# Regrouping the small work around a cross-attention: where an operand split, a squared ReLU and two normalisations stand in their queues

## The chip, the cores and the metric

The kernel runs on one core of a Trainium2 chip. The metric is device time in microseconds (us): the median of three runs of the kernel before is 1214.94 us (1213.47 to 1216.7).

## The reference

There are 8 batch elements. Each goes through a grouped cross-attention of 256 queries over 1601 context rows (32 query heads, 8 key/value heads, head size 8), then a residual and a layer norm, and then one RWKV-like block, whose last part is the feed-forward step in which the square of a ReLU stands:

```python
q = hidden_state @ Wq + bq; k = ctx @ Wk + bk; v = ctx @ Wv + bv
attn = softmax(q k^T / sqrt(8) + mask); out = (attn @ v) @ Wo + bo
x = layernorm(out + hidden_state) * gamma + beta
...
s = a + w_t[..., :, None] * s          # scan over 256 tokens, per head 8 x 8
...
rr = jax.nn.sigmoid(xr2 @ Wfr.T)
kk = jnp.square(jax.nn.relu(xk2 @ Wfk.T))
return x1 + rr * (kk @ Wfv.T)
```

## The kernel before, in words

Each engine runs one instruction list in program order; semaphores tie the lists together. The kernel goes through turns it = 0 to 9. In turn `it` five batch elements are at work, each in another stage: f = it+2 (its K, V and Q projection), a = it+1 (its K and Q are stored, stacked and loaded back), b = it (its attention: scores, exp, weighing), c = it-1 (output projection, first layer norm, token mixing, state scan), d = it-2 (feed-forward and output). Turns 0 to 7 hold an attention; turns 8 and 9 only drain c and d. A turn has 52 steps. In each step TensorE (PE) scores two tiles (`score_tile`), ScalarE (ACT) takes the exp of both (`exp_tile`), and PE weighs them with V (`weigh`). The matmuls of the other elements are hung on steps by hand (`score_rows` and `side` of the PE program); ACT has its own `side(step, c, d)`, run after the two exps of a step.

K and Q go into the scores as three bf16 parts. GpSimd (POOL) makes the parts: `split_q` is four instructions on 128x512, `split_k` four on 64x1601 (`split_k_high` the first, `split_k_mid` the next two, `split_k_low` the last). The parts are stored by SyncE's DMA queue (`store_q_parts`, `store_k_parts`), and `load_stacks(a, 0)` brings them back at step 26 of the turn in which a is next to be attended.

POOL's list in a turn is: `copy_v(b, 1)`, `add_bo(c)` (L535: adds a bias row to `x_rows`, which SyncE loads at step 0), `root(c, 0)` and `root(c, 1)` (L527 and L530: the inverse square root of two layer norms, for which VectorE (DVE) waits), `mixed`, `first_state`, `read_out(c)`, `copy_v(a, 0)`, then for f `split_k_high`, `root(c, 2)`, `split_k_mid`, a wait for DVE's `xk2_ready`, `split_q`, `split_k_low`.

DVE's list at the head of a turn is: `keep_output(c, 3)` (L1218), `relu_square(d)` (L1314, L1315), `norm_output(c, 3)` (L1225, L1232), the copy of the turned attention (L1366), `keep_v(a, 0)`, `see_mask(a, 0)`, the sum x0 (L1374), its moments, the wait for `root(c, 0)`, three instructions on x0 (L1251, L1378, L1379), `keep_v(a, 1)` (L1161, L1162), the moments again, `write_out(d)` (L1320, L1324), the wait for `root(c, 1)`, xn (L1251), and then the four reduces of the sub-rounds (L1171).

PE's sub-rounds of b stand at steps 9 to 12 (`B_ROUNDS`). The first waits for `ff_used(d)`, which L1320 of `write_out` signals, and for `keep_v(a, 1)`; each later one waits for the reduce of the round ahead of it:

```python
                pe.wait_ge(sub_reduced[g].sem, sub_reduced[g].at(n, r))
...
                    if r == 0:
                        if d is not None:
                            pe.wait_ge(ff_used.sem, ff_used.at(d))
```

In the middle of the turn DVE runs eight `state_pass` (L1284, then the scan L1291). `norm_output(b, 0)` must come before PE's product with Wr at step 24, `norm_output(b, 1)` before PE's K/V projection of f at step 30. A score tile waits for the exp of the tile two ahead of it, as the scores have two PSUM buffers.

Of the kernel before, what the change touches and what calls it, by code (L numbers as in the profile page):

```python
# [92 lines left out]
def build(nc, dram, out):  # L93
    ctx = ExitStack()
    with ctx:
# [160 lines left out]
        kk_ready, rr_ready = (sig(n) for n in ("kk_ready", "rr_ready"))  # L256
# [50 lines left out]
        def _(sp):  # L307
# [87 lines left out]
            def all_turns(lo, general):  # L395
# [19 lines left out]
                for it in range(lo, hi + 2):  # L415
                    f, a, b, c, d = elements(it, lo)
                    for step in range(STEPS):
                        if general and b is not None:
                            chunk_masks(b, step)
                        if step == 0:  # L420
                            if b is not None:
                                load_stacks(b, 1)
                            if c is not None:
                                load_x_rows(c)
                        if step == (8 if it == lo else 4) and a is not None:
                            if it == lo and not general:
                                load_mask(a)
                            store_q_parts(a)
                            store_k_parts(a)
                        if step == 12 and d is not None and it <= hi:  # L430
                            store_out(d)
                        if general and step == 13 and b is not None:
                            full_masks(b, 1)
                        if step == 16 and b is not None:
                            shift_to_dram(b, 1)
                            shift_to_stack(b, 1)
                        if step == 18 and c is not None:
                            spread_v(c)
                        if step == 20 and f is not None:
                            if not general:  # L440
                                sp.wait_ge(mask_seen.sem, mask_seen.at(a))
                            sp.wait_ge(kv_proj.sem, kv_proj.at(a))
                            sp.wait_ge(q_proj.sem, q_proj.at(a))
                            load_ctx(f)
                            load_x_t(f)
                        if step == 26 and a is not None:
                            load_stacks(a, 0)
                        if general and step == 35 and a is not None:
                            full_masks(a, 0)
                        if step == 38 and a is not None:  # L450
                            shift_to_dram(a, 0)
                            shift_to_stack(a, 0)
                        if step == 44 and f is not None and not general:
                            load_mask(f)
# [22 lines left out]
        def _(pool):  # L477
# [18 lines left out]
            def split_k_high(a):  # L496
# [3 lines left out]

            def split_k_mid(a):
# [4 lines left out]

            def split_k_low(a):
# [69 lines left out]
            def all_turns(lo):  # L577
# [3 lines left out]
                for it in range(lo, hi + 2):  # L581
# [7 lines left out]
                    if it == lo and a is not None:  # L589
                        split_q(a)  # L590
                        split_k_high(a)
                        split_k_mid(a)
                        split_k_low(a)
# [14 lines left out]
                    if f is not None:  # L608
                        split_k_high(f)
                    if c is not None:  # L610
                        root(c, 2)
                    if f is not None:
                        split_k_mid(f)
                        if c is not None:
                            pool.wait_ge(xk2_ready.sem, xk2_ready.at(c))
                        split_q(f)
                        split_k_low(f)
# [23 lines left out]
        def _(act):  # L641
# [23 lines left out]
            def side(step, c, d):  # L665
                if d is not None:
                    if step == 0:
# [49 lines left out]
        def _(pe):  # L717
# [130 lines left out]
            def score_rows(step, it, lo, general):  # L848

                f, a, b, c, d = elements(it, lo)  # L850
                if a is not None:
# [4 lines left out]
                    elif step == (8 if it == lo else 7):  # L856
                        if d is not None:
                            pe.wait_ge(kk_ready.sem, kk_ready.at(d))
# [34 lines left out]
            def side(step, it, lo, general):  # L893
                f, a, b, c, d = elements(it, lo)
                if d is not None and step == 0:
                    pe.wait_ge(xk2_ready.sem, xk2_ready.at(d))
                    product(wsq["Wfk"], xk2, 7, kk_done)
# [85 lines left out]
                if d is not None:  # L983
                    if step == 6:
# [40 lines left out]
                if c is not None:  # L1025
                    if step == 14:
# [3 lines left out]
                        elif d is not None:  # L1030
                            pe.wait_ge(kk_ready.sem, kk_ready.at(d))
# [95 lines left out]
        def _(dve):  # L1127
# [184 lines left out]
            def relu_square(d):  # L1312
                dve.wait_ge(kk_done.sem, kk_done.at(d))
                link(nc.vector.tensor_scalar(kk_relu[:, :, :], halves(7), 0.0, None, ALU.max))  # L1314
                nc.vector.tensor_tensor(kk_c[:, :, :], halves(7), kk_relu[:, :, :], ALU.mult).then_inc(kk_ready.sem, 1)  # L1315

# [10 lines left out]
            def all_turns(lo, general):  # L1327
# [20 lines left out]
                for it in range(lo, lo + B + 2):  # L1348
# [12 lines left out]
                    if d is not None:  # L1361
                        relu_square(d)
                    if c is not None:
# [45 lines left out]
                    if c is not None:  # L1409
# [13 lines left out]
                        mix_of(c, 4)  # L1423
                    if b is not None:
                        norm_output(b, 0, 6)
                    if c is not None:
                        state_pass(c, 1)
# [14 lines left out]
                    if b is not None:  # L1442
                        norm_output(b, 1, 5)
                    if c is not None:
# [3 lines left out]
                        state_pass(c, 5)  # L1448
                        dve.wait_ge(v_ready.sem, v_ready.at(c))
# [128 lines left out]
```

## Time and profile before

| what | value |
|---|---|
| time, median of 3 runs | 1214.94 us |
| the profiled execution's own time | 1214.94 us |
| its span, first to last instruction | 1213.1 us |
| PE busy | 1043.7 us (86%) |
| ACT busy | 859.8 us (71%) |
| DVE busy | 631.0 us (52%) |
| POOL busy | 300.4 us (25%) |
| mean granted TensorE clock | 0.948 of full speed |

The span is divided into turns: `x_rows` of turns 1 to 7 is issued by SyncE at 196.35, 323.47, 453.77, 584.06, 714.37, 844.65 and 973.79 us, which is the last thing ahead of a turn's first score tiles. Turns with all five elements are 130.3 us apart. A busy share is an average over a turn; whether a piece of work costs time is read from who waits at its end.

### The profile page before, as it was taken

What the parts mean: (1) busy time and instruction counts of PE and PEld (TensorE: products, weight loads), DVE (VectorE), ACT (ScalarE), POOL (GpSimd) and SP (SyncE); (2) the same over time, 40 slices, a digit from 0 to 9 for tenths busy, and PEclk for the clock granted to TensorE, in tenths of its full rate; (3) what the DMA queues carried; (4) which work ended last, traced back from release to release, by engine and by line L of the source; (5) the groups of instructions that cost most, each with busy time, mean ns of one, the idle gap of its engine ahead of it and who ended that gap; (6) DMA issues with size and microseconds to landing.
All of it is one profiled execution on the core that took longest, in us unless ns stands there. A gap on an engine that the chain in (4) does not pass through costs nothing.

```text
span 1213.1 us, 18191 instructions
## 1 busy us (share of the span) xinstructions
PE 1043.7 (86%) x7100; PEld 376.7 (31%) x7100; DVE 631.0 (52%) x1129; ACT 859.8 (71%) x937; POOL 300.4 (25%) x349
## 2 busy tenths in 40 slices
PE   3059999999999999999999999999998899886664
PEld 1012222332334233333333233323332233323312
DVE  5324032575474656484557546565647344734464
ACT  1127988888878888778888878888787987892010
POOL 6204024041402332231314141224123011400130
PEclk9559999999999999999999999999999999998766
DMA  5643414181317224441427141803352023200310
GB/s 178 164 98 109 111 57 102 19 157 36 85 56 136 34 67 106 64 105 56 109 34 144 57 82 39 161 9 87 87 74 32 2 52 46 35 1 10 50 21 11
DMA packets 65565, 87.47 MB, mean 72 GB/s; under 512 B 8208, under 2 KB 48192, under 8 KB 65472
## 3 DMA queue, kind: packets, MB, share of 16 engines
q1 hardware_dynamic: 63536, 82.91, 31.7%
q0 software_dynamic: 1936, 3.32, 1.0%
q8 instruction: 58, 0.95, 0.3%
q14 instruction: 35, 0.29, 0.1%
HBM read 50.74 MB, written 18.62 MB: 57 GB/s over the span
## 4 chain that ended last, share of the span: by engine, by line
PE 44%; ACT 17%; DVE 14%; issue 12%; DMA 6%; SPq 3%; POOL 2%; POOLq 0%; DVEq 0%; ACTq 0%
PE psum L719 44%; ACT probs L663 15%; DMA vs<-v_c 5%; DVE row_max L1171 3%; DVE vs L1284 2%; DVE vs L1291 2%; SPq L371 2%; POOL vs L557 1%; DVE k_stack L1512 1%; ACT L663 1%; ACT L695 1%; POOL xm L540 1%; DVE xa L1258 1%; SPq L330 1%; POOL vs L548 1%
## 5 line engine op out<-in xcount | busy, mean ns | idle before, releaser
L663 ACT ACTIVATE probs<-psum 128x1024 f32<-128x1024 f32 (+1 forms) x832 | 799.0, 1022 | 219.2 <-PE psum L719 217.6
L719 PE MATMUL psum<-probs,v_aug 128*9 128x512 f32 (+1 forms) x3328 | 415.2, 597 | 0.1
L719 PE MATMUL psum<-q_stack,k_stack 64*128 64x512 bf16 (+1 forms) x1664 | 291.1, 388 | 48.4 <-ACT probs L663 37.0
L719 PEld LDWEIGHTS psum<-q_stack,k_stack 64*128 64x128 bf16 (+1 forms) x1664 | 71.7, 94 | 415.5 <-ACT probs L663 351.5
L557 POOL TENSOR_TENSOR vs<-r_c,vs 128x512 f32<-128x512 f32 x64 | 86.1, 1356 | 103.0 <-DVE tmp L1438 57.5
L719 PEld LDWEIGHTS psum<-probs,v_aug 128*9 128x9 f32 (+1 forms) x3328 | 61.7, 89 | 157.5 <-issue 145.4
L1171 DVE TENSOR_REDUCE row_max<-psum 128x8 f32<-128x1024 f32 x64 | 78.1, 1220 | 45.2 <-PE psum L719 44.7
L1291 DVE TENSOR_TENSOR_SCAN vs<-w_c,vs 128x514 f32<-128x514 f32 x64 | 89.3, 1395 | 21.7 <-POOL vs L548 19.9
L540 POOL TENSOR_TENSOR xm<-tmp,xa 128x512 f32<-128x512 f32 x40 | 43.0, 1090 | 207.8 <-DVE tmp L1278 207.8
L1218 DVE COPY o_raw<-psum 128x512 f32<-128x512 f32 x32 | 22.1, 690 | 96.8 <-PE psum L719 96.7
L719 PE MATMUL psum<-k_stack,q_stack 48*128 48x128 bf16 x512 | 26.5, 223 | 46.1 <-DMA q_stack<-q_stacked 29.8
L527 POOL TENSOR_TENSOR rstd<-moments,eps 128x2 f32<-128x2 f32 x24 | 4.7, 195 | 246.7 <-DVE moments L1244 246.7
L1278 DVE SCALAR_TENSOR_TENSOR tmp<-psum,chan,sx 128x256 f32<-128x256 f32 x80 | 33.4, 473 | 49.8 <-PE psum L719 49.8
L1284 DVE TENSOR_TENSOR vs<-k_c,vs 128x512 f32<-128x512 f32 x64 | 58.6, 916 | 0.3
L719 PE MATMUL psum<-ctx_t,w_kv 128*128 128x400 f32 (+1 forms) x128 | 50.1, 528 | 0.7 <-ACT kv L646 0.7
L499 POOL CAST k_parts<-kv 64x1601 bf16<-64x1601 f32 x7 | 10.6, 1519 | 129.3 <-DVE kv L1149 129.3
L1149 DVE TENSOR_SCALAR kv<-psum,b_kv 128x400 f32<-128x400 f32 (+1 forms) x28 | 17.6, 630 | 39.5 <-PE psum L719 39.5
L719 PEld LDWEIGHTS psum<-k_stack,q_stack 48*128 48x128 bf16 x512 | 18.2, 96 | 62.0 <-issue 58.3
L1486 DVE RECIPROCAL xm<-xm 128x512 f32<-128x512 f32 x8 | 26.8, 3347 | 7.1 <-ACT xm L695 7.1
L719 PEld LDWEIGHTS psum<-ctx_t,w_kv 128*128 128x128 f32 x128 | 23.3, 195 | 20.2 <-issue 6.5
L1166 DVE TENSOR_REDUCE mask_max<-ctx_t 128x1 f32<-128x1601 f32 x16 | 28.8, 1810 | 0.0
L1140 DVE TENSOR_SCALAR q<-psum,chan 128x256 f32<-128x256 f32 x16 | 7.0, 480 | 40.1 <-PE psum L719 24.5
(175 smaller groups left out, 1072.1 us busy)
## 6 DMA issues: line engine op xcount, KB each, us to landing
vs<-v_c SPq DMA_DIRECT2D x64, 257.0 KB, 7.6
ctx_t<-in_mask SPq DMA_DIRECT2D x8, 1601.0 KB, 6.5
k_stacked<-k_parts SPq DMA_DIRECT2D x48, 200.1 KB
k_stack<-k_stacked SPq DMA_DIRECT2D x32, 300.2 KB, 6.7
ctx_t<-in_ctx_t SPq DMA_DIRECT2D x24, 400.0 KB, 6.4
q_stacked<-q_parts SPq DMA_DIRECT2D x96, 64.0 KB, 2.5
q_stack<-q_stacked SPq DMA_DIRECT2D x32, 192.0 KB, 7.2
ctx_t<-in_ctx_t SPq DMA_DIRECT2D x8, 401.0 KB, 6.3
```

The costliest lines, as they stand in the source:

```text
L371: sp.dma_start(vs[:, j, :, :].rearrange("p e l -> p (e l)"), src.broadcast_to([16, HD, EC * (L + 1)]))\
L540: nc.gpsimd.tensor_tensor(xm[MIX_ORDER[n]][:, :, :], tmp[n % 2][:, :, :], xa[:, :, 1:L + 1], ALU.add)\
L557: nc.gpsimd.tensor_tensor(vs[:, j, :, 0:L], r_c[:, :, :], vs[:, j, :, 0:L], ALU.mult)\
L663: nc.scalar.activation(probs[turn_step % NP][t][0:w, :, :], ps[t][0:w, :, :], ACT.Exp).then_inc(exped.sem, 1)
L719: return nc.tensor.matmul(dst, lhsT, rhs, start=start, stop=stop)
L1166: nc.vector.tensor_reduce(mask_max[:, a, lc:lc + 1], ctx_t[:, lc, :], AX.X, ALU.max, apply_absolute_value=True).then_inc(mask_seen.sem, 1)
L1171: nc.vector.tensor_reduce(row_max[:, 8 * r:8 * r + 8], psum[:, 6:8, :].rearrange("p a (u k) -> p (a u) k", k=P), AX.X, ALU.max)\
L1218: nc.vector.tensor_copy(o_raw[:, :], po).then_inc(o_kept.sem, 1)
L1278: last = nc.vector.scalar_tensor_tensor(tmp[n % 2][:, e, :], halves(at)[:, e, :], vec(f"s{f}", e), sx[:, e, :], ALU.add, ALU.mult)
L1284: nc.vector.tensor_tensor(vs[:, j, :, 1:L + 1], k_c[:, :, :], vs[:, j, :, 1:L + 1], ALU.mult)\
L1291: nc.vector.tensor_tensor_scan(flat, w_c[:, :, :].rearrange("p e l -> p (e l)"), flat, 0.0, ALU.mult, ALU.add)\
L1486: link(nc.vector.reciprocal(std_o[:, :, :], std_o[:, :, :]))
```

## The change

Four things are moved; no arithmetic is added or dropped.

1. POOL's two splits no longer run for f at the end of a turn, but for the same element (then called a) in the next turn, whole and one after the other, between `add_bo(c)` and `root(c, 0)`.
2. `relu_square(d)` goes from DVE to ACT, as a Relu and a Square in `side` at step 2. PE's transposes into PSUM bank 7 wait for the first of the two (`kk_relued`), the product with Wfv for the second.
3. In PE's `side` at step 0 the product with Wfk comes behind `turn_output(c, 3)` in place of ahead of it.
4. On DVE `norm_output(b, 0)` comes behind `state_pass(c, 1)`, and `norm_output(b, 1)` behind `g_c` and `state_pass(c, 5)`.

SyncE's stores of the parts stand at step 8 in place of 4 in the order of the list; nothing stands between these two places.

```diff
-                        if step == (8 if it == lo else 4) and a is not None:
+                        if step == 8 and a is not None:
...
                     if c is not None:
                         add_bo(c)
-                    if it == lo and a is not None:
+                    if a is not None:
                         split_q(a)
-                        split_k_high(a)
-                        split_k_mid(a)
-                        split_k_low(a)
+                        split_k(a)
                     if c is not None:
                         root(c, 0)
                         root(c, 1)
...
-                    if f is not None:
-                        split_k_high(f)
                     if c is not None:
                         root(c, 2)
-                    if f is not None:
-                        split_k_mid(f)
-                        if c is not None:
-                            pool.wait_ge(xk2_ready.sem, xk2_ready.at(c))
-                        split_q(f)
-                        split_k_low(f)
...
             def side(step, c, d):
                 if d is not None:
+                    if step == 2:
+                        act.wait_ge(kk_done.sem, kk_done.at(d))
+                        nc.scalar.activation(kk_relu[:, :, :], halves(7), ACT.Relu).then_inc(kk_relued.sem, 1)
+                        act.wait_ge(kk_relued.sem, kk_relued.at(d))
+                        nc.scalar.activation(kk_c[:, :, :], kk_relu[:, :, :], ACT.Square).then_inc(kk_ready.sem, 1)
...
-                if d is not None and step == 0:
-                    pe.wait_ge(xk2_ready.sem, xk2_ready.at(d))
-                    product(wsq["Wfk"], xk2, 7, kk_done)
...
                 if d is not None:
-                    if step == 6:
+                    if step == 0:
+                        pe.wait_ge(xk2_ready.sem, xk2_ready.at(d))
+                        product(wsq["Wfk"], xk2, 7, kk_done)
+                    elif step == 6:
...
-            def relu_square(d):
-                dve.wait_ge(kk_done.sem, kk_done.at(d))
-                link(nc.vector.tensor_scalar(kk_relu[:, :, :], halves(7), 0.0, None, ALU.max))
-                nc.vector.tensor_tensor(kk_c[:, :, :], halves(7), kk_relu[:, :, :], ALU.mult).then_inc(kk_ready.sem, 1)
...
                         mix_of(c, 4)
+                        state_pass(c, 1)
                     if b is not None:
                         norm_output(b, 0, 6)
                     if c is not None:
-                        state_pass(c, 1)
                         state_pass(c, 2)
...
                         state_pass(c, 4)
-                    if b is not None:
-                        norm_output(b, 1, 5)
-                    if c is not None:
                         dve.wait_ge(gt_ready.sem, gt_ready.at(c))
...
                         state_pass(c, 5)
+                    if b is not None:
+                        norm_output(b, 1, 5)
+                    if c is not None:
```

## Rows read from the trace of the kernel before

**Rows 1.** Busy time by engine in one whole turn (x instructions), clock, DMA.

```profile
454.00:584.00 130.00, 124.96 (x887) 45.45 (x883) 76.19 (x139) 106.60 (x116) 35.18 (x36) 1.00 0.38 80
```

**Rows 2.** POOL busy in the three stretches that hold one element's splits.

```profile
560.30:562.00 1.70, 1.52 (x1) 1.00 0.75 166
572.88:577.70 4.82, 4.71 (x3) 1.00 0.00 0
582.20:588.92 6.72, 6.45 (x5) 1.00 0.95 148
```

**Rows 3.** Timeline, POOL's add_bo and root, turns 1, 2, 4, 7: start, us.

```profile
203.48 1.27 POOL L535 TENSOR_TENSOR x_rows<-x_rows,rows 128x512 f32<-128x512 f32 x1 [3.74 <-DMA x_rows<-in_x]
211.12 0.20 POOL L527 TENSOR_TENSOR rstd<-moments,eps 128x2 f32<-128x2 f32 x1 [6.37 <-DVE moments L1244]
...
330.63 1.28 POOL L535 TENSOR_TENSOR x_rows<-x_rows,rows 128x512 f32<-128x512 f32 x1 [1.64 <-DMA x_rows<-in_x]
340.53 0.19 POOL L527 TENSOR_TENSOR rstd<-moments,eps 128x2 f32<-128x2 f32 x1 [8.62 <-DVE moments L1244]
...
591.64 1.28 POOL L535 TENSOR_TENSOR x_rows<-x_rows,rows 128x512 f32<-128x512 f32 x1 [2.06 <-DMA x_rows<-in_x]
601.12 0.20 POOL L527 TENSOR_TENSOR rstd<-moments,eps 128x2 f32<-128x2 f32 x1 [8.20 <-DVE moments L1244]
...
981.42 1.27 POOL L535 TENSOR_TENSOR x_rows<-x_rows,rows 128x512 f32<-128x512 f32 x1 [4.43 <-DMA x_rows<-in_x]
```

**Rows 4.** Timeline, DVE, head of turn 4, and one row of turn 1.

```profile
215.13 0.43 DVE L1161 COPY v_st<-psum 128x256 f32<-128x256 f32 x1 [0.72 <-PE psum L740]
...
589.74 0.69 DVE L1315 TENSOR_TENSOR xm<-psum,tmp 128x512 f32<-128x512 f32 x1
...
603.70 0.69 DVE L1379 TENSOR_TENSOR x<-x,rows 128x512 f32<-128x512 f32 x1
606.02 0.42 DVE L1161 COPY v_st<-psum 128x256 f32<-128x256 f32 x1 [1.62 <-PE psum L740]
...
609.61 1.23 DVE L1171 TENSOR_REDUCE row_max<-psum 128x8 f32<-128x1024 f32 x1
```

**Rows 5.** Timeline, PE, head of turn 4: a score tile, sub-rounds 0 and 1.

```profile
593.98 0.39 PE L719 MATMUL psum<-q_stack,k_stack 64*128 64x512 bf16 x2 [0.47 <-ACT probs L663]
...
609.18 0.39 PE L719 MATMUL psum<-k_stack,q_stack 48*128 48x128 bf16 x8
...
611.03 0.39 PE L719 MATMUL psum<-k_stack,q_stack 48*128 48x128 bf16 x8
```

**Rows 6.** SyncE's issue of x_rows, turns 4 and 7.

```profile
584.06 0.47 SPq L362 DMA_DIRECT2D x_rows<-in_x  x1
...
973.79 0.47 SPq L362 DMA_DIRECT2D x_rows<-in_x  x1
```

**Rows 7.** Groups by line, ACT: count, busy us, mean ns.

```profile
L663 ACT ACT_TABLE_LOAD x7 | 9.0, 1283 | 0.1
...
L692 ACT ACTIVATE xm<-xm 128x512 f32<-128x512 f32 x8 | 5.0, 619 | 21.6 <-DVE xm L1477 21.6
```

**Rows 8.** Timeline, middle of turn 4, DVE and PE's product with Wr.

```profile
645.08 0.48 DVE L1232 TENSOR_TENSOR attn<-psum,r_den 128x32 f32<-128x32 f32 x4
...
646.64 1.23 DVE L1291 TENSOR_TENSOR_SCAN vs<-w_c,vs 128x514 f32<-128x514 f32 x1
...
647.50 1.99 PE L719 MATMUL psum<-xm,w_Wr 128*128 128x256 f32 x8
```

**Rows 9.** Middle of turn 4: a state pass and the sub-round of a.

```profile
659.85 1.62 DVE L1284 TENSOR_TENSOR vs<-k_c,vs 128x512 f32<-128x512 f32 x1
...
667.61 0.40 PE L719 MATMUL psum<-k_stack,q_stack 48*128 48x128 bf16 x8 [0.86 <-DVE row_max L1171]
```

**Rows 10.** A stop of PE in turn 0 (timeline), and the clock after it (windows).

```profile
109.73 0.44 PE L719 MATMUL psum<-k_stack,q_stack 48*128 48x128 bf16 x8 [1.90 <-DVE row_max L1171]
...
109.00:112.00 3.00, 2.27 (x18) 0.47 (x18) 1.81 (x2) 1.02 (x1) 2.86 (x3) 0.66 0.43 109
```

More of the change, by code:

```diff
@@ L255, in build @@
         kk_done, rr_done, ff_done = (sig(n, 2) for n in ("kk_done", "rr_done", "ff_done"))
-        kk_ready, rr_ready = (sig(n) for n in ("kk_ready", "rr_ready"))
+        kk_relued, kk_ready, rr_ready = (sig(n) for n in ("kk_relued", "kk_ready", "rr_ready"))
         ff_used, out_ready, out_stored = sig("ff_used"), sig("out_ready"), sig("out_stored", 16)
@@ L494, in copy_v, with split_k @@
                   .then_inc(v_copied[g].sem, 1)
-            def split_k_high(a):
+            def split_k(a):
                 pool.wait_ge(kv_biased.sem, kv_biased.at(a))
@@ L499, in split_k_high @@
                 nc.gpsimd.tensor_copy(k_parts[:, 0, :], kv32[0:64, :]).then_inc(k_high.sem, 1)
-            def split_k_mid(a):
                 pool.wait_ge(k_high.sem, k_high.at(a))
@@ L505, in split_k_mid @@
                 nc.gpsimd.tensor_copy(k_parts[:, 1, :], k_rest[:, :]).then_inc(k_mid.sem, 1)
-            def split_k_low(a):
                 pool.wait_ge(k_mid.sem, k_mid.at(a))
@@ L857, in score_rows @@
                         if d is not None:
-                            pe.wait_ge(kk_ready.sem, kk_ready.at(d))
+                            pe.wait_ge(kk_relued.sem, kk_relued.at(d))
                         elif it > lo:
@@ L1030, in side @@
                         elif d is not None:
-                            pe.wait_ge(kk_ready.sem, kk_ready.at(d))
+                            pe.wait_ge(kk_relued.sem, kk_relued.at(d))
                         mixes(c, [(2, 5), (1, 7)])
@@ L1360, in all_turns @@
                         keep_output(c, 3)
-                    if d is not None:
-                        relu_square(d)
-                    if c is not None:
                         norm_output(c, 3, 5)
@@ L1441, in all_turns @@
                         state_pass(c, 4)
-                    if b is not None:
-                        norm_output(b, 1, 5)
-                    if c is not None:
                         dve.wait_ge(gt_ready.sem, gt_ready.at(c))
```

## The prediction

> **What bounds the kernel now.** I read the busy line first, then the windows turn by turn, then the timelines of one whole turn on every engine (turn 4, 584 to 714 us). In a whole turn of 130 us PE is busy 124.96 us at full clock, ACT 106.6, DVE 76.2, POOL 35.2 [rows 1]. So PE's list is nearly gapless, and whatever makes PE stop for a microsecond is paid almost in full; the reader should look for what PE waits for, not for who is busy. DVE and POOL have idle time in plenty, but in chains: most of it is waiting for PE. The question for each moved piece is therefore what PE stands behind at that place.
>
> At the head of a turn the chain is: `x_rows` lands, POOL adds the bias, DVE makes moments, POOL's `root(c, 0)` answers, DVE finishes x0, then `keep_v`, moments, `write_out`, xn, and then the reduces for which PE's sub-rounds wait. In turn 4 the last xn ends where the first reduce starts, at 609.61; that reduce ends at 610.84 and PE's sub-round 1 starts at 611.03 [rows 4, 5]. The slack of PE against this chain is under 0.2 us; I take 0.15.
>
> **The splits on POOL.** The parts of one element take 1.52 + 4.71 + 6.45 = 12.7 us [rows 2], with the gaps between eight dependent instructions about 13.0. Before, 11.2 us of it ran at the end of a turn while POOL had nothing else, and the rest in a gap too. After, all of it stands between `add_bo` and `root(c, 0)`. `add_bo` can't start before `x_rows` lands, so in turn 4 POOL is free for the root at 591.64 + 1.28 + 13.0 = 605.9, where it was wanted at 601.12: 4.8 late [rows 3]. The same subtraction gives 6.6 late in turn 1 (203.48 + 1.27 + 13.0 against 211.12), 4.4 in turn 2 [rows 3], and 6.0, 4.7 and 5.0 in turns 3, 5 and 6, which repeat the pattern. Only turns 1 to 6 have both an element a and an element c: six turns. Idle POOL time between `add_bo` and the root was 8.2 us in turn 4 [rows 3]; that is the cover, and the splits exceed it.
>
> What is late next: DVE's three instructions on x0 ended at 604.39, and then DVE stood 1.62 us until PE had turned V [rows 4]. That wait disappears into the delay. So in turns 2 to 6 each lateness shrinks by 1.62 and by PE's 0.15; in turn 1 by 0.72 [rows 4] and 0.15. Sum for turns 2 to 6: 4.4 + 6.0 + 4.8 + 4.7 + 5.0 = 24.9, less 8.9, is 16.0. Turn 1: 6.6 - 0.9 = 5.7.
>
> Does `x_rows` land at another time once the 12 stores of the Q parts are no longer issued right behind it? Turn 7 has no such stores in the kernel before: issue 973.79, use 981.42, 7.6 us; turn 4 has them: 584.06 to 591.64, 7.6 us [rows 3, 6]. So no; I keep a gain of 1.5 us a turn as an outer bound. The stores themselves move 10 us or more later, but are wanted only at step 26, some 60 us into the turn; the waits in front of them on SyncE's queue hold up only the store of the output and the shift, at steps 12 and 16. At the end of the turn POOL's absence lets DVE's xn go faster, but PE turned it there without waiting: nothing.
>
> **Relu and Square on ACT.** The nearest row is the Square of `d_sq`, 128x512, 0.62 us [rows 7], so two make 1.25. They stand behind the exp of step 2, where ACT already runs without a gap and PE waits 0.47 us for it [rows 5]: there is no cover, and PE's next tile is 1.25 later. PE's transposes of `turn_output(c, 3)` lose the product that covered DVE's copy: 0.35 more. Together 1.6 us. In turns 2 to 6 this lies inside the delay above, since PE then waits anyway at step 9; a turn pays the later of the two, not both. Only turn 7, with an element d and no splits, pays 1.6. DVE gets rid of two instructions of 0.69 [rows 4], but in a stretch in which it waits. Turn 8 has no attention to cover anything, and there those 1.4 us of DVE came ahead of the normalisation; the product with Wfk (as long as Wr's, 1.99 [rows 8]) comes into their place partly. I take -0.8 for turns 8 and 9, bounds -1.5 and 0.
>
> In the trace a Square ran between exps without a table load, while Sqrt had one on each side, 1.28 us apiece [rows 7]; a Relu on ACT does not occur. The Trainium skill ("ScalarE: Activation LUTs", section "Table sets: the hidden batching unit") puts relu into the exp set, which would cost nothing; the same page's "Rules for kernel authors" says to use VectorE for relu, which speaks against this move. By the first rule the term stays 1.25 us.
>
> **The normalisations on DVE.** `norm_output(b, 0)` ended at 645.56, and PE's product with Wr, which needs it, started at 647.50: 1.94 of slack. The state pass that now comes first took from there to 647.87, 2.3 us [rows 8]: 0.4 late, perhaps 0.7 with contention or 0 without. `norm_output(b, 1)` moves by 3 us towards PE's projection of f. But behind that PE waited 0.86 us for DVE's reduce [rows 9], and DVE's own total there is unchanged, so this delay is largely swallowed. I take 0.5 a turn, bounds 0 and 1.1, in the seven turns 1 to 7: +3.5, bounds 0 and 8.
>
> **The clock.** In turn 0 PE once stood 1.90 us, and in the 3 us window around and behind it the mean granted clock was 0.66, which is two thirds of it at the lower of the two levels [rows 10]: half speed over 2 us costs 1.0 us there, up to 1.7 with what may lie beyond the window. Turn 1 now has stops of some 5.7 us together; I take +1.7 for it and none elsewhere, since in turns 2 to 6 the delay is broken up (1.6 at steps 2 to 5, about 0.9 and 0.7 at the first two sub-rounds). Outer bound: such a fall in each of six turns, +10.
>
> **Sum.** 16.0 + 5.7 + 1.6 + 3.5 + 1.7 - 0.8 = 27.7 us. The profiled execution took 1214.94 us, of which 1213.1 is the span, and it equals the median of the three runs: 1242.6, say 1243.
>
> **The rivals.**
> - *The splits are stretched by DVE* (1270). POOL and DVE slow each other: a state pass's product that has 0.69 us alone took 1.62 beside POOL [rows 9]. If the splits, now beside DVE's busiest stretch, took a third longer, each of six turns would pay 4.5 more: +27. Against it: in 593 to 606 DVE reads PSUM or one SBUF tensor at a time. The Trainium skill ("GPSIMD Engine Reference", section "Key points") names just two-input and two-port VectorE instructions as those that contend; by that rule, with which the slow product agrees, the stretch is small.
> - *A smaller loss* (1227). `x_rows` lands 1.5 us earlier without the stores, the middle costs nothing, and PE, after its stop, finds the exps done and saves its next waits on ACT (0.47 in [rows 5]): 27.7 - 9 - 3.5 - 3.
> - *Relu needs a table of its own*. Two loads of 1.28 [rows 7] beside each Relu would be +2.6 in turn 7 and, beyond PE's remaining wait of 1.6, +1 in five turns, +2.6 at the drain: about 1253.
> - *The lateness is hidden, and the change gains* (1208). This is decided at one place: whether the splits fit between `add_bo` and the root. Below 8.2 us they would, and DVE's lighter head and an xn without POOL beside it would be left, at most 1 us in each of seven turns. For it speaks only that PE's trace shows no wait for POOL's root itself; against it 13.0 against 8.2.
> - *The change does nothing measurable*: it would need the same cover. The order of SyncE's list is in fact unchanged, but POOL's is not.
>
> **How the numbers follow.** Forecast as worked out 0.70; stretched splits or repeated clock falls 0.10; smaller loss 0.10; table loads 0.04; hidden with a gain 0.03; no change 0.03. The range takes in the bounds of the terms: low 27.7 - 9 - 3.5 - 3 = 12, so 1227; high with the middle's 8, four or five falls of the clock and 1 us more on the splits a turn, +19: 1262. Both ends leave out about 2 in 10. Under 0.3% (3.6 us) a change of this kernel can't be told from none. Slower 0.94, same 0.03, faster 0.03.
>
> **What the changed profile would show.** POOL: L535, then eight split instructions without a pause, then the root, its rows saying that it waited for nothing. DVE's x (L1251) waiting 4 to 6 us longer for POOL's rstd in turns 1 to 6, and not in turn 7. PE waiting for DVE's row_max or `ff_used` at steps 9 and 10. Turns 3 to 5 some 133.5 to 135 us apart, where they were 130.3. ACT: two instructions of 0.6 us behind the sixth exp, no new table load. PE waiting up to 0.7 us ahead of Wr. The forecast is wrong if the root is not late by 4 to 6 us, if PE's list had more slack behind step 12 than I read, or if the clock falls in every turn.

## The result, and the profile after

The changed kernel takes 1242.8 us (median of 4 runs, 1239.51 to 1243.42), the kernel before 1214.97 in the same comparison (4 runs): a ratio of 1.0234, 95% interval 1.0219 to 1.025. It is slower by 27.8 us. The profiled execution took 1244.15 us with a span of 1242.3, which is 29.2 longer than the span before; the steps below are added up to these 29.2.

The way to read the loss is to take the same PE instruction in both traces and follow its shift. At SyncE's issue of `x_rows`, the start of a turn, the shift is -1.1 us in turn 1, then +5.7, +9.2, +12.8, +16.0, +19.7 and, in turn 7, +27.2; the end stands at +29.2. So nearly all of it comes turn by turn.

The cause is on POOL's timeline, head of turn 4 (start, us, engine, line, operation, tiles; in brackets the idle time before it and who ended it):

```profile
604.00 1.28 POOL L531 TENSOR_TENSOR x_rows<-x_rows,rows 128x512 f32<-128x512 f32 x1 [4.00 <-DMA x_rows<-in_x]
605.22 0.62 POOL L510 CAST q_parts<-q 128x512 bf16<-128x512 f32 x1
...
608.93 1.51 POOL L499 CAST k_parts<-kv 64x1601 bf16<-64x1601 f32 x1
610.52 3.22 POOL L501 TENSOR_TENSOR k_rest<-kv,k_parts 64x1601 f32<-64x1601 f32 x1
613.81 1.51 POOL L503 CAST k_parts<-k_rest 64x1601 bf16<-64x1601 f32 x1
615.40 3.01 POOL L505 TENSOR_TENSOR k_parts<-k_rest,k_parts 64x1601 bf16<-64x1601 f32 x1
618.37 0.19 POOL L523 TENSOR_TENSOR rstd<-moments,eps 128x2 f32<-128x2 f32 x1
```

Before, the root stood 9.5 us behind the start of `add_bo` and had idled 8.20 [rows 3]; now it stands 14.4 behind it and has waited for nothing. 605.22 to 618.41 is 13.2 us for the eight split instructions. DVE waits 4.15 us for it where it waited 1.17, and DVE's own moments came 1.5 us later than before, so the root is 4.5 us late against the turn's start. DVE's timeline, same place:

```profile
619.45 0.73 DVE L1242 TENSOR_SCALAR x<-x,moments,rstd 128x256 f32<-128x256 f32 x2 [4.15 <-POOL rstd L526]
...
621.68 0.42 DVE L1152 COPY v_st<-psum 128x256 f32<-128x256 f32 x1
...
624.54 0.73 DVE L1242 TENSOR_SCALAR xn<-x,moments,rstd 128x256 f32<-128x256 f32 x2
625.19 1.22 DVE L1162 TENSOR_REDUCE row_max<-psum 128x8 f32<-128x1024 f32 x1
```

The wait of 1.62 us that `v_st` had [rows 4] is gone: it was swallowed. Over the whole kernel, one row of the list of waits in each trace (who waited for whom: us in total, times, longest), first before, then after:

```profile
DVE x L1251 <- POOL rstd L530: 9.3, 8, 1.2
```

```profile
DVE x L1242 <- POOL rstd L526: 29.4, 8, 8.5
```

In turns 2 to 6 PE pays in small pieces. Its timeline in turn 4, from the reordered `turn_output` to the second sub-round, which answers to [rows 5]:

```profile
600.17 0.63 PE L802 MATMUL psum<-ident,o_raw 128*128 128x128 f32 x4 [0.37 <-DVE o_raw L1209]
...
607.33 0.39 PE L710 MATMUL psum<-q_stack,k_stack 64*128 64x512 bf16 x2 [1.02 <-ACT probs L649]
608.24 0.39 PE L710 MATMUL psum<-q_stack,k_stack 64*128 64x512 bf16 x2 [0.52 <-ACT probs L649]
...
623.95 0.40 PE L710 MATMUL psum<-k_stack,q_stack 48*128 48x128 bf16 x8 [0.34 <-DVE xm L1306]
...
626.55 0.40 PE L710 MATMUL psum<-k_stack,q_stack 48*128 48x128 bf16 x8 [0.68 <-DVE row_max L1162]
```

The two waits on `probs` come from the two new instructions of ACT, here on its timeline; no table load stands ahead of either:

```profile
605.11 0.59 ACT L655 ACTIVATE tmp<-psum 128x512 f32<-128x512 f32 x1
605.73 0.63 ACT L657 ACTIVATE xm<-tmp 128x512 f32<-128x512 f32 x1
```

In turn 1, which has no element d and so no Relu, PE pays mostly in one piece:

```profile
221.24 0.61 PE L710 MATMUL psum<-k_stack,q_stack 48*128 48x128 bf16 x8 [3.89 <-DVE v_st L1153]
```

The second thing to read is the granted clock, with the windows of the stretches in which it was low. Columns: stretch, its length, PE, PEld, DVE, ACT and POOL busy (instructions), the mean granted clock, the DMA share, GB/s. First after:

```profile
221.50:224.90 3.40, 3.14 (x20) 0.42 (x14) 2.20 (x8) 1.24 (x2) 0.89 (x2) 0.54 0.49 178
955.30:958.80 3.50, 3.50 (x24) 0.68 (x16) 0.59 (x1) 0.44 (x1) 0.00 (x0) 0.54 0.02 5
975.80:982.70 6.90, 6.40 (x28) 1.18 (x28) 3.68 (x5) 4.80 (x6) 0.00 (x0) 0.52 0.01 2
1013.40:1016.80 3.40, 3.40 (x21) 0.40 (x13) 0.00 (x0) 0.88 (x2) 0.00 (x0) 0.54 0.00 0
1108.90:1112.40 3.50, 3.50 (x18) 0.38 (x20) 2.94 (x5) 2.26 (x3) 0.00 (x0) 0.54 0.00 0
```

Two more, at 340.9 and 876.8 us, are all but hidden: with them the heads of turns 2 and 6 cost 3.1 and 3.3 us, while those of turns 3 to 5, which have none, cost 3.0, 2.8 and 3.2. The kernel before had one in turn 0 (so had the one after), none in turns 1 to 7, and then several in the drain, of which this is the first:

```profile
1107.10:1113.90 6.80, 6.49 (x16) 5.07 (x16) 1.94 (x7) 0.00 (x0) 0.68 (x2) 0.53 0.00 0
```

### The profile page after: what moved, and what is told of

The parts are those of the page before. It is cut to its first block, busy times and chain, and to the rows that moved or that the text cites. A ratio compares the mean times of both kernels' runs of the same rounds, so it can differ in the third digit from the quotient of the medians.

```text
span 1242.3 us, 18191 instructions
## 1 busy us (share of the span) xinstructions
PE 1050.1 (85%) x7100; PEld 374.4 (30%) x7100; DVE 615.0 (50%) x1113; ACT 870.0 (70%) x953; POOL 305.6 (25%) x349
## 4 chain that ended last, share of the span: by engine, by line
PE 35%; issue 20%; DVE 14%; ACT 13%; POOL 8%; DMA 6%; SPq 3%; POOLq 0%; DVEq 0%; ACTq 0%
PE psum L710 35%; ACT probs L649 10%; DMA vs<-v_c 5%; DVE row_max L1162 3%; DVE vs L1282 2%; SPq L371 2%; POOL k_rest L501 1%; POOL k_parts L505 1%; DVE vs L1275 1%; POOL xm L536 1%; DVE k_stack L1495 1%; POOL vs L553 1%; ACT L649 1%; ACT L686 1%; DVE xa L1249 1%
## 5 line engine op out<-in xcount | busy, mean ns | idle before, releaser
L710 PE MATMUL psum<-probs,v_aug 128*9 128x512 f32 (+1 forms) x3328 | 423.8, 608 | 0.1
L1282 DVE TENSOR_TENSOR_SCAN vs<-w_c,vs 128x514 f32<-128x514 f32 x64 | 101.8, 1591 | 21.7 <-POOL vs L544 19.9
L536 POOL TENSOR_TENSOR xm<-tmp,xa 128x512 f32<-128x512 f32 x40 | 45.6, 1156 | 206.3 <-DVE tmp L1269 206.3
L488 POOL COPY v_aug<-v_st 128x384 f32<-128x384 f32 x16 | 8.1, 505 | 161.7 <-PE psum L710 160.0
L1275 DVE TENSOR_TENSOR vs<-k_c,vs 128x512 f32<-128x512 f32 x64 | 47.0, 735 | 0.3
```

The lines of the kernel that those rows point to most:

```text
L536: nc.gpsimd.tensor_tensor(xm[MIX_ORDER[n]][:, :, :], tmp[n % 2][:, :, :], xa[:, :, 1:L + 1], ALU.add)\
L710: return nc.tensor.matmul(dst, lhsT, rhs, start=start, stop=stop)
L1275: nc.vector.tensor_tensor(vs[:, j, :, 1:L + 1], k_c[:, :, :], vs[:, j, :, 1:L + 1], ALU.mult)\
L1282: nc.vector.tensor_tensor_scan(flat, w_c[:, :, :].rearrange("p e l -> p (e l)"), flat, 0.0, ALU.mult, ALU.add)\
```

## The experiments

All are compared with the kernel before, which had medians of 1215.04, 1214.6 and 1214.85 us in the three sets of runs. In every diff the lines are those of the kernel before unless it says otherwise.

**1. The splits alone.**

```diff
-                    if it == lo and a is not None:
+                    if a is not None:
                         split_q(a)
                         split_k_high(a)
                         split_k_mid(a)
                         split_k_low(a)
                     if c is not None:
                         root(c, 0)
...
-                        split_k_high(f)
...
-                        split_k_mid(f)
-                        split_q(f)
-                        split_k_low(f)
```

> The kernel before with the splits alone moved between add_bo and root(c, 0); the squared ReLU, the product with Wfk and the normalisations stay. Theory (the chain behind the root sets the head of a turn): heads of turns 1 to 6 cost about what they do in the changed kernel, 6.3 us in turn 1 and about 3.1 in each of turns 2 to 6, since there the ReLU lies inside the same delay: +22 us, with falls of the clock up to +27, so 1237 to 1242. In turn 4 PE's second sub-round is 3 us later against the turn's start, and PE is not late at all before step 9. Rival (costs add up: the ReLU and the normalisations carry half of the loss): 1228 or less.

Measured 1240.38 us, ratio 1.0215 (1.0183 to 1.0246): the splits carry nearly all of the loss. Its heads cost 6.1 us in turn 1 and 3.1, 4.9, 3.0, 3.3 and 3.7 in turns 2 to 6, and up to the product with Wfv nothing is lost. PE stops in one piece in each of them; behind the two longest stops, 3.42 us in turn 1 and 3.49 in turn 3, the clock fell, behind the others (2.1 to 2.7 us) it didn't. PE's timeline in turn 3:

```profile
490.96 0.40 PE L711 MATMUL psum<-k_stack,q_stack 48*128 48x128 bf16 x8 [3.49 <-DVE xm L1312]
...
491.58 1.89 PE L711 MATMUL psum<-probs,v_aug 128*9 128x512 f32 x8
```

At full clock these eight take 1.04 us. In the changed kernel the lateness reaches PE in pieces of at most 1.02 us, as the rows of turn 4 above show, and turn 3's head costs 3.0.

**2. Everything but the splits.** The diff of the change without its parts on POOL and on the stores.

```diff
+                        nc.scalar.activation(kk_relu[:, :, :], halves(7), ACT.Relu).then_inc(kk_relued.sem, 1)
...
+                        nc.scalar.activation(kk_c[:, :, :], kk_relu[:, :, :], ACT.Square).then_inc(kk_ready.sem, 1)
...
-                    if d is not None:
-                        relu_square(d)
...
+                        state_pass(c, 1)
```

> The changed kernel with POOL's splits left where they were before (end of the turn, for f). Theory: without the late root nothing covers the ReLU on ACT and the uncovered copy ahead of turn_output, so 1.5 us in each of turns 2 to 7, 0.5 a turn for the normalisations, about -1 at the drain: +9 to +12 us, so 1224 to 1227. Rival (the pieces add up to the whole, ReLU and order 0.5 a turn as little else is late): 1219 to 1221.

Measured 1230.75 us, ratio 1.0133 (1.011 to 1.0157): +15.7, more than the 9 to 12 expected. 25.3 from the splits and 15.7 from the rest make 41.0, and the whole change costs 27.8: in turns 2 to 6 PE waits for one lateness or the other. The excess over the expectation is mainly the clock's: in the trace the heads with a fall behind the Relu (turns 2, 4 and 6) cost 3.1 us, turn 3's without one 1.5. Experiments 3 and 4 take it apart.

**3. Relu and Square on ACT, with the new order of the product with Wfk; and 4. without it.** Here is the part that both share, and the order that only the first has:

```diff
+                    if step == 2:
+                        act.wait_ge(kk_done.sem, kk_done.at(d))
+                        nc.scalar.activation(kk_relu[:, :, :], halves(7), ACT.Relu).then_inc(kk_relued.sem, 1)
+                        act.wait_ge(kk_relued.sem, kk_relued.at(d))
+                        nc.scalar.activation(kk_c[:, :, :], kk_relu[:, :, :], ACT.Square).then_inc(kk_ready.sem, 1)
...
-                if d is not None and step == 0:
-                    pe.wait_ge(xk2_ready.sem, xk2_ready.at(d))
-                    product(wsq["Wfk"], xk2, 7, kk_done)
```

> The kernel before with the squared ReLU on ACT and the product with Wfk behind turn_output, nothing else. Theory: with no late root to cover them they cost 1.6 us in each of turns 2 to 7, less about 1 to 4 at the drain: +6 to +9, so 1221 to 1224; the remaining 3 to 5 us of all_but_splits are the normalisations and falls of the clock. Rival (the cost of all_but_splits, +15.7, is this part alone): 1229 to 1231.

> As relu_and_order, but the product with Wfk stays ahead of turn_output, where it covers DVE's copy of the output. Theory: 0.35 us a turn less than relu_and_order, 1.25 in each of turns 2 to 7: +6 to +7.5, so 1221 to 1222. Rival (DVE's lighter head makes up for ACT): 1215 or less.

Measured 1227.52 us, ratio 1.0102 (1.0086 to 1.0118), with the order, and 1229.35, 1.0116 (1.0098 to 1.0135), without it. The intervals overlap, so the order's 0.35 us can't be told by the times; the traces show it: PE waits 0.37 ahead of `turn_output` with it, and not at all without it. Both are dearer than expected. The two traces side by side in turn 4 say why. PE's timeline without the new order:

```profile
597.41 0.39 PE L724 MATMUL psum<-q_stack,k_stack 64*128 64x512 bf16 x2 [1.02 <-ACT probs L663]
598.33 0.39 PE L724 MATMUL psum<-q_stack,k_stack 64*128 64x512 bf16 x2 [0.52 <-ACT probs L663]
598.56 0.65 PE L745 MATMUL psum<-ident,kv 64*128 64x64 f32 x8
599.14 3.51 PE L724 MATMUL psum<-probs,v_aug 128*9 128x512 f32 x16
```

and with it:

```profile
597.78 0.39 PE L724 MATMUL psum<-q_stack,k_stack 64*128 64x512 bf16 x2 [1.03 <-ACT probs L663]
598.70 0.39 PE L724 MATMUL psum<-q_stack,k_stack 64*128 64x512 bf16 x2 [0.52 <-ACT probs L663]
...
599.51 1.90 PE L724 MATMUL psum<-probs,v_aug 128*9 128x512 f32 x16
```

The stops are the same. Behind them the sixteen products take 3.51 us in one and 1.90 in the other. Where the clock fell, the turn lost 2.8 to 3.0 us (without the order, all of turns 2 to 6) or 3.1 to 3.4; where it didn't, 1.5 (turns 4 and 7 with the order) or 1.15 (turn 7 without it). So the move costs 1.15 us, or 1.5 with the order, close to the prediction's 1.25 and 1.6, and a fall of 3.4 us adds some 1.6. The window of the first of those falls, without the order (the four others repeat it, at 466.5, 599.7, 732.8 and 865.9):

```profile
333.40:336.80 3.40, 3.40 (x20) 0.48 (x12) 2.07 (x2) 0.51 (x1) 0.00 (x0) 0.55 0.51 183
```

**5. The normalisations alone.**

```diff
                         mix_of(c, 4)
+                        state_pass(c, 1)
...
-                        state_pass(c, 1)
...
-                    if b is not None:
-                        norm_output(b, 1, 5)
```

(`norm_output(b, 1)` comes back behind `g_c` and `state_pass(c, 5)`.)

> The kernel before with the two normalisations alone moved on DVE. Theory (from the changed kernel's trace: 0.8 us at the product with Wr, about 1 more at the projection of f, given back at the sub-rounds of a, where PE waited for DVE anyway): 0.4 to 0.5 us a turn over seven turns, +3.5, so 1218 to 1219. Rival (a normalisation that is late stops PE and nothing is given back): 1.8 a turn, +12.

Measured 1218.93 us, ratio 1.0037 (1.0024 to 1.0051). PE's wait ahead of Wr, in turn 4, against none before [rows 8]:

```profile
648.73 1.97 PE L719 MATMUL psum<-xm,w_Wr 128*128 128x256 f32 x8 [0.76 <-DVE attn L1232]
```

At the K/V projection PE waits another 1.19. All but 0.5 us of the two comes back at the sub-rounds of a, where PE waited anyway: at the start of turns 1 to 6 the shift is -1.1, -0.6, -0.1, +0.4, +0.9 and +1.4. In turn 7, which has no a, nothing comes back: 0.8 us stay, and a fall of the clock at 1081.4 us adds 1.3.

**6. The K split alone.** Q's four instructions stay where they were.

```diff
                     if it == lo and a is not None:
                         split_q(a)
+                    if a is not None:
                         split_k_high(a)
                         split_k_mid(a)
                         split_k_low(a)
...
-                        split_k_high(f)
...
-                        split_k_mid(f)
...
-                        split_k_low(f)
```

> The kernel before with split_k alone moved between add_bo and root(c, 0); split_q stays at the end of the turn. 9.3 us of POOL time are in the way in place of 13.0. Theory: in turn 4 the root is 592.9 + 9.3 - 601.1 = 1.1 us late, inside DVE's wait of 1.6 us for PE, so nothing; by the same sum 2.3 late in turn 3, 0.5 of it paid, and 2.9 in turn 1, 2.0 paid: +3 us, so 1217 to 1219. Rival (cost in proportion to the time moved): 9.3 of 13.0 of 22 us, +16, so 1231.

Measured 1219.69 us, ratio 1.003 (1.0015 to 1.0046). This is the test of the threshold: 9.5 us of splits into a gap of 8.2. The root stands at 605.09 in turn 4, against 601.12 [rows 3] and a shift of 2.4: 1.6 us late, and the 1.62 us behind it [rows 4] take that up. Only turn 1, which has 0.72 there, pays (from -0.3 to +2.4, with a fall of the clock at 222.2 us in it); turn 3 doesn't pay the 0.5 expected of it. Then the shift is flat to the middle of turn 6. After that it grows to 5.9 by two falls of the clock, at 953 us and 1083 us, in places that the edit doesn't touch.

**7. The stores late.** Only the time at which SyncE stores the parts of Q and K moves, from step 4 to step 14.

```diff
-                        if step == (8 if it == lo else 4) and a is not None:
+                        if step == (8 if it == lo else 14) and a is not None:
```

> The kernel before with SyncE's stores of the parts at step 14 of its list in place of 4, behind the store of the output: they then go out some 15 to 23 us later in each turn, about as late as, or later than, in the changed kernel; POOL's work stays where it was. Theory (the stores are wanted only at step 26): no change, 1214 to 1217. Rival (part of the loss of the changed kernel, and most of that of splits_behind_roots, is stores that land late): +4 us or more.

Measured 1214.09 us (10 runs), ratio 0.9991 (0.998 to 1.0002): late stores cost nothing. In turn 4 the first of them is issued 25.4 us behind `x_rows`, in the changed kernel 12.2. The profiled execution of this run serves a second end: in turn 6 its clock fell behind the 2.84 us in which ACT loads two tables around the Sqrt and PE has nothing to do. That stop is in turns 6 and 7 of every kernel here. PE's timeline, first before, then with the late stores, then in the changed kernel:

```profile
951.31 0.39 PE L719 MATMUL psum<-q_stack,k_stack 64*128 64x512 bf16 x2 [2.84 <-ACT probs L663]
951.63 1.05 PE L719 MATMUL psum<-probs,v_aug 128*9 128x512 f32 x8
```

```profile
948.65 0.61 PE L719 MATMUL psum<-q_stack,k_stack 64*128 64x512 bf16 x2 [2.84 <-ACT probs L663]
949.19 1.90 PE L719 MATMUL psum<-probs,v_aug 128*9 128x512 f32 x8
```

```profile
976.30 0.61 PE L710 MATMUL psum<-q_stack,k_stack 64*128 64x512 bf16 x2 [2.84 <-ACT probs L649]
976.84 1.90 PE L710 MATMUL psum<-probs,v_aug 128*9 128x512 f32 x8
```

One and the same stop was followed by full clock once and by half clock twice, and the shift grew by 2.2 and 2.3 us there. The twelve traces hold 24 such stops, and at 16 of them the clock fell, from 1.3 us before the stop's end to 1.6 behind it; in four traces it fell at one of the two and not at the other. The kernel before varies by itself: in the third set its four fastest executions (1211.8 to 1212.3 us) had a mean clock of 0.952, its four slowest (1216.8 to 1217.3) 0.945 to 0.949. So a fall behind this stop needs no edit, and it is not put down to one here.

**8. The splits behind both roots**, which should take them off the path. Against the changed kernel:

```diff
-                    if a is not None:
-                        split_q(a)
-                        split_k(a)
                     if c is not None:
                         root(c, 0)
                         root(c, 1)
+                    if a is not None:
+                        split_q(a)
+                        split_k(a)
```

> The changed kernel with the two splits moved down by two entries of POOL's list: behind root(c, 1), ahead of the first mixed(c, 0). In the trace of before POOL is idle for 15.4 us there, and the splits take 13.0. Theory (only what exceeds the cover costs): the splits are free again although their stores go out still later than in the changed kernel, so the time is that of the version without the move, 1224 to 1227. Rival (the loss comes from the late stores of the parts, or from the splits running beside DVE's work at the head of the turn): 1238 or more.

Measured 1281.62 us, ratio 1.0567 (1.0524 to 1.0611). The expectation was wrong by 55 us, and this is the most instructive run of the study. DVE's timeline in turn 4:

```profile
639.26 1.94 DVE L1243 TENSOR_SCALAR xn<-x,moments,rstd 128x256 f32<-128x256 f32 x2
...
644.06 0.99 DVE L1250 TENSOR_SCALAR xa<-psum,chan 128x256 f32<-128x256 f32 x2
644.96 2.80 DVE L1253 COPY xa<-first_rows 128x2 f32<-128x2 f32 x1
...
649.66 3.64 DVE L1259 SCALAR_TENSOR_TENSOR mix<-sx,chan,xa 128x256 f32<-128x256 f32 x2
```

and POOL's beside it:

```profile
644.50 3.23 POOL L501 TENSOR_TENSOR k_rest<-kv,k_parts 64x1601 f32<-64x1601 f32 x1
647.80 2.06 POOL L503 CAST k_parts<-k_rest 64x1601 bf16<-64x1601 f32 x1
649.94 3.08 POOL L505 TENSOR_TENSOR k_parts<-k_rest,k_parts 64x1601 bf16<-64x1601 f32 x1
```

Before, the three took 0.73, 0.16 and 0.87 us. The copy of 256 numbers begins at 644.96 and ends at 647.76, where POOL's L501 ends at 647.73; the mix ends at 653.30, behind POOL's L505 at 653.02. The row of the mix joins two instructions; the first ran its usual 0.48 us, and the one that was held is the second, which starts behind L505's 649.94:

```profile
650.06 3.23 DVE L1259 SCALAR_TENSOR_TENSOR mix<-sx,chan,xa 128x256 f32<-128x256 f32 x1
```

Of xn, too, it is the second: from 639.88 to 641.20, beside POOL's L512 from 639.89 to 641.05. The reads from PSUM (L1250) are not touched. An instruction was not slowed, it was held until POOL's had ended. It goes the other way too: POOL's L503, 1.51 us alone, took 2.06 where a DVE instruction on two SBUF tensors (`sx`, 647.79) had begun just ahead of it. The Trainium skill ("SBUF — State Buffer", section "SBUF: two separate sides") has this rule: of a GpSimd instruction and a VectorE one that is in a two-port mode or reads two SBUF tensors (the latter only against a GpSimd instruction that reads SBUF, as all of these do), the first to start gets the shared ports for its whole length and the other is blocked. The ends of the copy and the mix agree with it to 0.03 and 0.3 us; for xn, whose two starts are 0.01 us apart, no row tells which was first. That the copy and xn are in a two-port mode is inferred from the hold. The three holds are 6.6 us a turn; PE stood 2.83 us for the reduce and 3.06 for the mix, and then ran 6.8 us at half clock in each of six turns. The shift grows by 8.7 us in turn 1 and by 10 to 13 in each of turns 2 to 6.

**9. Q's split behind the roots**, K's as before: four short instructions of 3.9 us in the place where 13.2 did the harm.

```diff
                         root(c, 0)
                         root(c, 1)
+                    if it > lo and a is not None:
+                        split_q(a)
...
-                        split_q(f)
```

> The kernel before with split_q alone moved to the place behind root(c, 1), in turns 1 to 6; split_k stays at the end of the turn. 3.8 us of POOL work in a gap of 15.4. Theory, formed from splits_behind_roots (some of DVE's instructions do not run beside POOL's and wait until a POOL instruction has ended: there xn took 1.94 us in place of 0.73, the copy of first_rows 2.80 in place of 0.16, mix 3.64 in place of 0.87): here only xn meets POOL, so 1.2 us in each of six turns, +7, and +4 to +10 with falls of the clock; the copy of first_rows and mix are as before, 0.16 and 0.87. Rival (a gap that is long enough is free, and splits_behind_roots lost its time by another cause): no change.

Measured 1220.66 us (6 runs, one of them 1230.46), ratio 1.0067 (1.0039 to 1.0095). DVE's timeline in turn 4:

```profile
610.73 1.95 DVE L1253 TENSOR_SCALAR xn<-x,moments,rstd 128x256 f32<-128x256 f32 x2
...
616.44 0.15 DVE L1263 COPY xa<-first_rows 128x2 f32<-128x2 f32 x1
...
618.50 0.87 DVE L1269 SCALAR_TENSOR_TENSOR mix<-sx,chan,xa 128x256 f32<-128x256 f32 x2
```

Only xn meets the splits and is held, by 1.2 us; the other two come when POOL is done and are untouched. The shift grows by 0.8 us in the head of turn 1 and by 1.1 in those of turns 2 to 6, and the clock falls in none of them. This isolates the hold from the clock and from the lateness of the root. The moved split has a second price, which the trace shows and which the expectation left out: Q's parts are stored 28.6 us behind `x_rows` in turn 4, the loads that bring K and Q back are issued 69.7 us behind it and not 65.7 as before, and in the middle of turns 3, 4 and 5 PE waits for Q's, in turn 4 so:

```profile
668.04 0.40 PE L721 MATMUL psum<-k_stack,q_stack 48*128 48x128 bf16 x8 [0.95 <-DMA q_stack<-q_stacked]
```

Most of that falls where PE waited for a reduce anyway [rows 9]; it costs 0.15 us each in turns 3 and 5. What delays the loads on SyncE's queue was not followed.

**10. The reduces of a's sub-rounds first.** PE waits 0.86 us in the middle of the turn for a reduce [rows 9] that DVE runs behind a state pass. The edit moves two reduces one place forward each.

```diff
+                    if a is not None:
+                        reduce_step(a, 0, 0, general)
...
-                        reduce_step(a, 0, 0, general)
...
+                        reduce_step(a, 0, 1, general)
...
-                    if a is not None:
-                        reduce_step(a, 0, 1, general)
```

> The kernel before with another order on DVE in the middle of a turn: the first two reduces of the sub-rounds of a come ahead of bias_kv(f, 0) and of state_pass(c, 7). In the trace of before PE waits there 0.86 and 0.50 us for row_max. Theory (PE's list is the bound, and its stops count): 0.5 to 1.0 us less in each of seven turns, -4 to -7, so 1208 to 1211. Rival (the state pass that is now later stops PE at the gather of step 34 for as long): no change.

Measured 1210.76 us (9 runs), ratio 0.9961 (0.9946 to 0.9977): faster than both kernels. PE's timeline in turn 4:

```profile
664.23 0.40 PE L719 MATMUL psum<-k_stack,q_stack 48*128 48x128 bf16 x8 [0.31 <-DVE row_max L1171]
```

The shift falls by 0.8 us a turn, from -0.5 to -4.4 at the start of turn 6; in turn 6 a fall of the clock at 945.7 us takes 1.3 back.

## Why the prediction came out as it did, point by point

- *Late root, turns 2 to 6*: 16.0 us forecast. From `x_rows` to the product of the mix the shift grows by 3.1, 3.0, 2.8, 3.2 and 3.3: 15.4. The way in which it came about (13.2 us against a gap of 8.2, less the 1.62 that DVE had idled) is the one in the traces, and experiment 6 shows the threshold from the other side. Against the turn's start the root was 4.4, 4.7, 4.5, 4.9 and 5.0 us late, where 4.4, 6.0, 4.8, 4.7 and 5.0 stood in the sum. One sign that the prediction named did not show: DVE's wait for the root grew from 1.2 us to between 2.5 and 4.6 in these turns, by 1.3 to 3.4 and not by 4 to 6, because the stops for the Relu (1.5 us, or 3.1 with a fall) had already delayed DVE's moments.
- *Late root, turn 1*: 5.7 plus 1.7 for the clock; measured 6.3, from -1.1 to +5.2. There the clock did fall, at 221.5; lateness and fall together cost 1.1 less than the two terms, although the root was 7.3 us late and not 6.6.
- *Relu and Square*: 1.6 us, hidden in turns 2 to 6. Near: two instructions of 0.59 and 0.63, no table load, 0.37 for the order, 1.5 in a turn without a fall. Turn 7 pays 3.2 and not 1.6, because the clock fell behind these stops, at 1013.4. The Trainium skill's placing of relu in the exp set ("ScalarE: Activation LUTs", section "Table sets: the hidden batching unit"), which the prediction relied on for one term, agrees with the trace. The section "Rules for kernel authors" of the same page, VectorE for a relu because it is faster per element in bf16, gave the better advice in experiments 3 and 4, though not for that reason: on this f32 tile ACT's 0.59 and 0.63 us are shorter than DVE's 0.69 [rows 4]. PE stands behind ACT at this place, and what DVE saved was idle time.
- *The normalisations*: 0.5 us a turn. Right in turns 1 to 5 (0.5 each), and in experiment 5; in turn 7, where no sub-round of a gives anything back, they cost 0.8.
- *The clock* is the step that failed: "+1.7 for it and none elsewhere". The trace has falls at 955.3, 975.8, 1013.4 and 1108.9 as well. Those at 975.8 and 1108.9 stand behind the stop of 2.84 us shown in experiment 7; the one at 1013.4 behind the stops of the Relu; the one at 955.3 behind two waits for exps (0.58 and 0.52) and one for a reduce of a, 0.79 us (as in experiment 2, at 944.5; in experiment 3 one came at 936.8 behind two waits for exps of 0.97 and 0.53 alone; the kernel before has such waits there too, without a fall). Turn 6 lost 4.2 us behind its head and turn 7 lost 2.1, where 0.5 each was forecast, and turn 7's head 1.6 too much: 6.9 us in all, of which 0.3 is the normalisation in turn 7 and 6.6 follow the falls. These were outside the sum, though inside the outer bound of +10.
- *The drain*: -0.8 forecast for turns 8 and 9; measured -3.2, from +32.5 at turn 7's product with Wfr to +29.3. At the turned attention the shift had fallen by 1.0, which is the term as meant. Another 1.7 is no gain of the change: in the kernel before, the product with w_o ran at half clock (3.78 us at 1107.41, 1.99 after). The prediction read the kernel before as if its clock were part of the kernel.
- *The start*: -1.1 us ahead of turn 1. Nothing of the change acts there; the experiments' traces differ by -0.3 to -3.0 at that point. Those of -2.3 to -3.0 are the ones in which turn 0 had no fall of the clock.

The terms: -1.1 + 6.3 + 15.4 + 3.1 + 8.8 (the middles of turns 1 to 7: 0.5, 0.5, 0.5, 0.5, 0.5, 4.2, 2.1) - 3.2 = 29.3, the 29.2 of the spans within rounding. The forecast of 27.7 met the 27.8 of the medians partly by luck: falls of the clock that it left out (+6.6) and the normalisation in turn 7 (+0.3) were set off by a drain (-2.4), a start (-1.1), a turn 1 (-1.1) and heads of turns 2 to 6 (-0.6) that all came out lower than forecast (each rounded). The profiled execution was itself 1.4 us above the median.

The rival *the splits are stretched by DVE* did not come true here: the eight instructions have their old durations, as DVE was idle, on PSUM or on a single SBUF tensor beside them. (The prediction says that of all of DVE's work from 593 to 606 us; two instructions in it read two SBUF tensors, L1378 and L1379 [rows 4], but they stand behind the root and so never met the splits.) Experiments 8 and 9 show that it was a real danger a few microseconds further on, and that the harm is done to DVE, not to the splits. *A smaller loss*: `x_rows` was used 7.7 us after its issue in turn 1 (195.24 to 202.92), where it had been 7.1, and 7.2 in turn 4 (596.81 to 604.00), as against 7.6 [rows 3, 6], so at most 0.4 us came from the missing stores in turn 4, not 1.5, and late stores by themselves change nothing (experiment 7). *Table loads* and *a hidden lateness* are refuted by the rows above.

Open: what decides whether the clock falls behind a stop of 1.0 and 0.5 us or behind one of 2.84. Of turns 2 to 6 it fell behind the Relu's stops in five in experiment 4, four in experiment 3, three in experiment 2, and two each in experiment 8 and the changed kernel. Stops of the same length went both ways.

## What to carry to other kernels

When work moves into a gap of an in-order queue, subtract: its length with the gaps between its instructions, less the idle time that ends at the next instruction somebody waits for, less the idle time further down that chain; 13.2 against 8.2 and 1.62 gave about 3.1 us a turn, and 9.5 gave none in turns 2 to 6. Before work is given to POOL, list what DVE does in the same microseconds: copies, instructions on a tensor and a scalar, and two-tensor instructions in SBUF can be held until POOL's instruction ends, so what even the shortest DVE instruction may cost goes up to the longest POOL instruction (2.80 us beside 3.23 here). And a clock fall in a trace is to be counted apart on both sides, in the kernel before as well, before a shift is put down to an edit.

## What the runs showed of the hardware

A DVE copy of 128x2 took 2.80 us instead of 0.16 beside a POOL instruction of 3.23, ending 0.03 us behind it; xn took 1.94 and 1.95 instead of 0.73 in two kernels, the mix 3.64 instead of 0.87. A low stretch of TensorE's clock inside turns 1 to 7 lasted 3.4 us, now and then 6.8, and 3.4 cost about 1.6 us of PE's time where nothing hid it. One followed stops of only 1.02 and 0.52 us (in five turns out of five with the Relu alone, in 16 of 25 over turns 2 to 6 of the five traces that have them), while the stop of 2.84 met one in 16 of 24 cases and in neither of the two in the kernel before.
